# Attention layer on one core: maxima, group products, projections and output halves at other places of a hand-written order

## The chip, the cores and the metric

The kernel runs on one core of one Trainium2 chip. The metric is the device time of one execution in microseconds (us). Before the change three runs gave a median of 2713.43 us (2713.05 to 2715.2). Engines are named as in the profile: PE is TensorE, DVE is VectorE, ACT is ScalarE, POOL is GpSimd, SP issues the DMAs.

## What is computed

Sixteen images of 256 channels and 32x32 = 1024 positions pass through two layers. The change touches the first, self-attention with four heads of 64 channels over the positions of an image:

```python
xn  = group_norm(x, weight, bias)                    # 8 groups of 32 channels
qkv = einsum('oc,bcn->bon', qkv_w, xn) + qkv_b       # q, k, v: 4 heads x 64 rows each
a   = softmax(einsum('bhci,bhcj->bhij', q, k) * sc)  # 1024 x 1024 per head
o   = einsum('bhij,bhcj->bhci', a, v)
y   = x + einsum('oc,bcn->bon', p_w, o) + p_b
```

The second layer (a depthwise convolution, windowed linear attention and two dense layers) follows in the same program, once the first has written its output to memory. Its code is not touched.

## The kernel before, in words

**Tiling.** A tile has 128 partitions. An image is two tiles of 128 channels x 1024 positions. Every factor of a product is split into an upper half, rounded to fp32r, and a lower half, the rest (names that end in _u and _l). So a product needs three matmuls where one would do without the split.

**Slots.** All products except the attention output use one ring of three PSUM slots of 128x1024 (SLOTS = 3). The n-th product of the program goes to slot n modulo 3, and PE may write it only after an engine has taken what the product three places earlier left there. The attention output collects in its own tile, av.

**The order.** The function products0 lists the products of one image. It runs over head h (0 to 3) and block j (0 to 7). At each (h, j) PE first does scores(h, j), four matmuls of 128x512. Then come up to two row_scores of the next head, two matmuls each (L383), of which DVE takes the row maxima (row_max, L695, into neg_max). Then comes whatever tables of numbers put at that (h, j): the values of this image (values, 24 pairs of halves), the query and key products of the coming heads (qk, 12 matmuls), the group means and variances of the coming image (group, tiny), the output projections (project, 6 matmuls). Last comes weigh, six matmuls that multiply the probabilities of two blocks earlier (LAG = 2) with the values: two with the upper half p_u (L425), two more with it (L427), two with the lower half p_l (L430). Each engine walks the same (h, j) grid in its own program, with its own tables, and semaphores tie them together. An engine runs its own list strictly in order. A table entry (h, j, 0) stands ahead of weigh, (h, j, 1) behind it. A pair is two heads: pair 0 is heads 0 and 1, pair 1 heads 2 and 3; what pair 0 finishes is done under head 2 of the same image (index 1 of the tables), what pair 1 finishes under head 0 of the next (index 0).

**Who frees what.** A scores slot is freed by ACT, which takes the exponential (p_f, L566) and then rounds it (p_u, L571). POOL subtracts the two (p_l, L899). A maximum's slot is freed by DVE. When eight maxima are there, PE turns them (turn_max, L397) and DVE writes them into the query tile (place_max, L703). A qk slot is copied by ACT (L544) and freed by DVE (lower_qk, L677). DVE copies a head's output out of av (copy_out, L713), while ACT takes its logarithm there (log_sum, L579) and later the reciprocal (L584). The first weigh of the next head waits for both. DVE then divides the pair's output (divide, L723) and rounds it (upper_out, L717), and POOL subtracts to get the lower half (lower_out, L904) that the projections need. Those are added by DVE to yt (L731 for pair 0, L734 for pair 1). The group norm of the coming image is a chain of DVE instructions (image_stats L745 and L749, group_spread L757 to L764, group_var L770, group_affine L778 to L790). ACT applies it (L596, L604), and POOL makes its lower half (lower_normed, L911).

**Places.** Image 0 and image 15 are written out on their own. The fourteen between are one loop. Image 0 has no values and no projection of an earlier pair. Image 15 has no coming image, so no group products, no qk products under head 2 and no maxima under head 3.

Of the kernel before, what the change touches and what calls it, by code (L numbers as in the profile page):

```python
# [7 lines left out]
F32 = mybir.dt.float32  # L8
F32R = mybir.dt.float32r
ALU = mybir.AluOpType  # L10
# [20 lines left out]
HEADS0 = 4  # L31


MAX_AT = ((0, 1, 2, 3, 3, 4, 5, 7), (2, 2, 3, 3, 4, 5, 5, 6), (0, 0, 1, 2, 2, 3, 4, 5), (1, 2, 2, 3, 3, 4, 5, 5))
TURN_AT = (6, 7, 6, 6)
V_AT = ((0, 2, 0), (0, 2, 0))
QK_AT = {1: ((0, 5, 0), (0, 6, 1)), 0: ((2, 5, 0), (2, 5, 0))}
GROUP_AT = ((0, 5, 0), (0, 7, 1))
PROJ_AT = {1: ((2, 7, 0), (3, 7, 0)), 0: ((0, 7, 1), (1, 5, 1))}
COPY_V_AT = ((0, 2), (0, 2))  # L40
COPY_QK_AT = {1: ((0, 5), (0, 6)), 0: ((2, 5), (2, 5))}
LOW_V_AT = ((0, 2), (0, 2))
LOW_QK_AT = {1: ((0, 5), (0, 6)), 0: ((2, 5), (2, 5))}
ADD_AT = {1: ((3, 0), (3, 6)), 0: ((1, 1), (1, 5))}
STATS_AT = (0, 4)
SPREAD_AT = (0, 5)
VAR_AT = (1, 1)
RSTD_AT = (0, 7)
AFFINE_AT = (1, 1)
NORM_AT = (((1, 3), (1, 3)), ((1, 5), (1, 7)))  # L50
XNL_AT = ((1, 4), (2, 2))
EMPTY_AT = 1
COPY_AT = 2
RECIPROCAL_AT = {1: (2, 2), 0: (0, 2)}
DIVIDE_AT = {1: (2, 4), 0: (0, 3)}
UPPER_AT = {1: (2, 4), 0: (0, 5)}
LOWER_AT = {1: (2, 3), 0: (0, 5)}


def products0(first, last):  # L60

    order = []
    for h in range(HEADS0):
        for j in range(8):
            order.append(("scores", h, j))
            if not (last and h == 3):
                order += [("max", (h + 1) % HEADS0, i) for i in range(8) if MAX_AT[h][i] == j]
                if j == TURN_AT[h]:
                    order.append(("maxT", (h + 1) % HEADS0))
            for at in ((h, j, 0), (h, j, 1)):  # L70
                if not first:
                    order += [("v", u) for u in range(2) if V_AT[u] == at]
                order += [("qk", 1, what) for what in range(2) if QK_AT[1][what] == at]
                if not last:
                    order += [("group", second) for second in (False, True) if GROUP_AT[second] == at]
                    order += [("qk", 0, what) for what in range(2) if QK_AT[0][what] == at]
                order += [("proj", 1, m) for m in range(2) if PROJ_AT[1][m] == at]
                if not first:
# [52 lines left out]
def layer0(nc, x, vectors, qkv_wT, p_wT, y):  # L131
    B, C, N = x.shape
# [14 lines left out]
    with ExitStack() as ctx:  # L147
# [35 lines left out]
        o_n = sb("o_n", [P, N])  # L183
        o_u, o_l = sb("o_u", [P, N], F32R), sb("o_l", [P, N], F32R)
# [144 lines left out]
        def _(pe):  # L329
# [147 lines left out]
            def blocks(b, sl, at, first, last):  # L477
# [3 lines left out]
                for what in range(2):  # L481
                    if QK_AT[1][what] == at:
                        qk(sl, b + 1, 1, what)
                if not last:
                    for second in (False, True):
                        if GROUP_AT[second] == at:
                            group(sl, b + 2, second)
                    for what in range(2):
                        if QK_AT[0][what] == at:
                            qk(sl, b + 2, 0, what)  # L490
# [7 lines left out]
            def image(b, sl, first=False, last=False):  # L498
                for h in range(HEADS0):
                    for j in range(JT):  # L500
                        scores(sl, b, h, j)
                        if not (last and h == 3):
                            for i in range(JT):
                                if MAX_AT[h][i] == j:
                                    row_scores(sl, b, h + 1, i)
                            if j == TURN_AT[h]:
                                turn_max(sl, (h + 1) % HEADS0)
# [162 lines left out]
        def _(dve):  # L670
# [44 lines left out]
            def upper_out(pairs):  # L715
                dve.wait_ge(o_n_ready, pairs)
                nc.vector.tensor_copy(o_u[:], o_n[:]).then_inc(o_u_ready, 1)  # L717
# [7 lines left out]
            def add_projection(sl, at, m, images):  # L725
                dve.wait_ge(x_again, DMA * images)
                it = sl["proj", at, m]
                dve.wait_ge(it.full, it.filled)
                src = it.tile
                if at:  # L730
                    nc.vector.scalar_tensor_tensor(out=yt[:, m, :], in0=src[:], scalar=out_bias[:, m:m + 1],  # L731
                                                   in1=yt[:, m, :], op0=ALU.add, op1=ALU.add).then_inc(it.free, 1)
                else:
                    nc.vector.tensor_tensor(yt[:, m, :], src[:], yt[:, m, :], ALU.add).then_inc(it.free, 1)  # L734
# [105 lines left out]
            def image(b, sl, first=False, last=False):  # L840
                for h in range(HEADS0):
                    for j in range(JT):
                        if j == COPY_AT and not (first and h == 0):
                            copy_out(4 * b + h, (h - 1) % HEADS0)
                        if not (last and h == 3):
                            for i in range(JT):
                                if MAX_AT[h][i] == j:
                                    row_max(sl, (h + 1) % HEADS0, i)
                            if j == TURN_AT[h]:
                                place_max(sl, (h + 1) % HEADS0)  # L850
# [32 lines left out]
            copy_out(4 * B, HEADS0 - 1)  # L883
            divide(2 * B)
            upper_out(2 * B)
            add_projection(tail_slots, 0, 0, B)
            add_projection(tail_slots, 0, 1, B)

# [2 lines left out]
        def _(pool):  # L891
# [10 lines left out]
            def lower_out(pairs):  # L902
                pool.wait_ge(o_u_ready, pairs)
                nc.gpsimd.tensor_tensor(o_l[:], o_n[:], o_u[:].bitcast(F32), ALU.subtract).then_inc(o_l_ready, 1)  # L904
# [47 lines left out]
                                    lower_normed(b + 2, t)  # L952

            for_images(pool, image)
            lower_out(2 * B)

# [874 lines left out]
```

## Time and profile before

| | us |
|---|---|
| runs, median of three | 2713.43 |
| profiled execution | 2712.18 |
| its span | 2710.5 |
| PE busy | 2585.7 (95%) |
| ACT busy | 1959.7 (72%) |
| DVE busy | 1824.9 (67%) |
| POOL busy | 1784.8 (66%) |
| p_l, 512 on POOL | 1228.7 |
| row maxima, 512 on DVE | 612.1 |

Times in the profile count from the start of the span. The 1.68 us between span and device time lie around it. A row of the timeline gives the start, the duration, the engine, the line of the kernel, the operation and its tiles, the number of instructions merged, and in brackets how long the engine was idle ahead of it and who ended that. Matmuls overlap: each of 128x512 is shown for about 0.39 us, while the next starts about 0.23 us behind it. The busy share of PE therefore hides short waits, and the distance from one start to the next shows them.

### The profile page before, as it was taken

The numbers are of one execution on the slowest core, as the hardware profiler recorded it, in microseconds if no ns is written. First come the engines' busy times: TensorE is split into PE (matmuls) and PEld (weight loads), VectorE is DVE, ScalarE is ACT, GpSimd is POOL, SyncE is SP. The second block draws the span as 40 slices with busy tenths as digits, with TensorE's granted clock in tenths as the row PEclk, the third lists the DMA queues.
The fourth block names the chain that finished last, engine by engine and source line by source line (L and its number), as shares of the span: only waits on it lengthen the run. The fifth ranks groups of instructions, "written<-read, shape, count | busy, mean of one in ns | idle before, by whom it ended". The sixth has DMA issues, their size and how long they took to land. (4 is left out here: it accounts for less than half of the span.)

```text
span 2710.5 us, 37238 instructions
## 1 busy us (share of the span) xinstructions
PE 2585.7 (95%) x12200; PEld 2091.0 (77%) x12200; DVE 1824.9 (67%) x2006; ACT 1959.7 (72%) x2152; POOL 1784.8 (66%) x781
## 2 busy tenths in 40 slices
PE   6999999999999999999999999996699999999995
PEld 5777787777878778787787877784578888888884
DVE  6666666666676665756666666662898888888861
ACT  4767767777776777767777676764378888888873
POOL 3768777687776868778687786866154646464633
PEclk9999999999999999999999999998799999999997
DMA  4323323332223423225233242231101010101000
GB/s 109 79 70 94 85 62 92 76 103 77 70 77 73 121 60 87 77 62 130 48 98 80 62 108 70 78 86 49 60 16 63 31 62 31 62 31 62 31 32 31
DMA packets 56145, 189.36 MB, mean 70 GB/s; under 512 B 8099, under 2 KB 10406, under 8 KB 56102
## 3 DMA queue, kind: packets, MB, share of 16 engines
q1 hardware_dynamic: 56102, 188.80, 25.8%
q8 instruction: 25, 0.41, 0.1%
q14 instruction: 18, 0.15, 0.0%
HBM read 54.55 MB, written 33.55 MB: 33 GB/s over the span
## 5 line engine op out<-in xcount | busy, mean ns | idle before, releaser
L899 POOL TENSOR_TENSOR p_l<-p_f,p_u 128x1024 fp32r<-128x1024 f32 x512 | 1228.7, 2408 | 410.3 <-ACT p_u L571 409.3
L695 DVE TENSOR_REDUCE neg_max<-slot 128x1 f32<-128x1024 f32 x512 | 612.1, 1220 | 325.8 <-PE slot L383 323.7
L566 ACT ACTIVATE p_f<-slot 128x1024 f32<-128x1024 f32 x512 | 524.7, 1025 | 333.4 <-PE slot L411 328.8
L571 ACT CAST p_u<-p_f 128x1024 fp32r<-128x1024 f32 x512 | 537.8, 1050 | 16.3
L425 PE MATMUL av<-p_u,v_on 128*128 128x512 f32 x1024 | 332.6, 406 | 5.9 <-ACT rec L579 3.3
L409 PE MATMUL slot<-qry,key 128*128 128x512 f32 x1024 | 323.9, 397 | 1.4 <-DVE qry L703 1.4
L430 PE MATMUL av<-p_l,v_on 128*128 128x512 f32 x1024 | 321.7, 395 | 2.6 <-POOL p_l L899 2.6
L427 PE MATMUL av<-p_u,v_lo 128*128 128x512 f32 x1024 | 322.6, 396 | 0.0
L411 PE MATMUL slot<-qry,key 128*128 128x512 f32 x1024 | 321.0, 394 | 0.0
L1522 DVE SCALAR_TENSOR_TENSOR conv<-y_pad,tap,conv 128x1024 f32<-128x1024 f32 x224 | 288.2, 1287 | 38.6 <-ACT conv L1313 31.0
L383 PE MATMUL slot<-key,qry 128*128 128x512 f32 x1024 | 296.9, 394 | 4.4 <-DVE v_lo L687 3.1
L383 PEld LDWEIGHTS slot<-key,qry 128*128 128x128 f32 x1024 | 192.2, 189 | 52.0 <-DMA key<-qk_l 3.8
L409 PEld LDWEIGHTS slot<-qry,key 128*128 128x128 f32 x1024 | 191.3, 188 | 52.1 <-DVE qry L703 6.9
L430 PEld LDWEIGHTS av<-p_l,v_on 128*128 128x128 f32 x1024 | 191.8, 188 | 50.8 <-POOL p_l L899 3.6
L411 PEld LDWEIGHTS slot<-qry,key 128*128 128x128 f32 x1024 | 192.9, 188 | 46.3
L425 PEld LDWEIGHTS av<-p_u,v_on 128*128 128x128 f32 x1024 | 182.1, 188 | 58.9 <-issue 15.5
L427 PEld LDWEIGHTS av<-p_u,v_lo 128*128 128x128 f32 x1024 | 192.4, 188 | 45.4
L544 ACT ACTIVATE qk_u<-slot,vecs 128x1024 fp32r<-128x1024 f32 x64 | 71.5, 1118 | 118.5 <-PE slot L335 118.5
L677 DVE SCALAR_TENSOR_TENSOR qk_l<-slot,vecs,qk_u 128x1024 fp32r<-128x1024 f32 x64 | 82.2, 1284 | 107.3 <-ACT qk_u L544 107.3
L1756 POOL TENSOR_TENSOR x<-x1wb,x 128x1024 f32<-128x1024 f32 x16 | 37.8, 2366 | 165.5 <-DVE x L1623 165.5
L1756 POOL TENSOR_TENSOR x<-x1wa,x 128x1024 f32<-128x1024 f32 x16 | 37.8, 2365 | 163.1 <-DVE x L1623 163.1
L904 POOL TENSOR_TENSOR o_l<-o_n,o_u 128x1024 fp32r<-128x1024 f32 x32 | 77.0, 2405 | 83.0 <-DVE o_u L717 83.0
(189 smaller groups left out, 4953.3 us busy)
## 6 DMA issues: line engine op xcount, KB each, us to landing
qry<-qk_u SPq DMA_DIRECT2D x128, 256.0 KB, 4.8
key<-qk_u SPq DMA_DIRECT2D x128, 256.0 KB, 3.7
key<-qk_l SPq DMA_DIRECT2D x64, 256.0 KB, 5.1
qry<-qk_l SPq DMA_DIRECT2D x64, 256.0 KB, 3.7
yt<-in_x SPq DMA_DIRECT2D x16, 1024.0 KB, 4.8
layer_out<-yt SPq DMA_DIRECT2D x16, 1024.0 KB, 4.1
y_in<-layer_out SPq DMA_DIRECT2D x16, 1024.0 KB, 4.8
out<-res SPq DMA_DIRECT2D x16, 1024.0 KB, 4.0
```

The source lines that it names most:

```text
L383: mm = nc.tensor.matmul(out[:, n], qry1[:, h % HEADS0, i * P:(i + 1) * P], key1[:, h % HEADS0, n], start=True, stop=True)
L409: nc.tensor.matmul(out[:, n], key1[:, h, jj], qry1[:, h, n], start=True, stop=False)
L411: mm = nc.tensor.matmul(out[:, n], key2[:, s, jj], qry2[:, s, n], start=False, stop=True)
L425: nc.tensor.matmul(av[:, n], upper, p_u[:, r, n], start=(j == 0), stop=False)
L427: nc.tensor.matmul(av[:, n], lower, p_u[:, r, n], start=False, stop=False)
L430: mm = nc.tensor.matmul(av[:, n], upper, p_l[:, r, n], start=False, stop=(j == JT - 1))
L566: nc.scalar.activation(p_f[:, g % WHOLE_RING, :], src[:], ACT.Exp, scale=SCALE).then_inc(it.free, 1)
L571: nc.scalar.copy(p_u[:, g % RING, :], p_f[:, g % WHOLE_RING, :]).then_inc(p_u_ready, 1)
L677: nc.vector.scalar_tensor_tensor(out=qk_l[:, what, :], in0=src[:], scalar=qkv_bias[:, CT * what + pair:CT * what + pair + 1], in1=qk_u[:, ...
L695: nc.vector.tensor_reduce(neg_max[:, i:i + 1], src[:], AX.X, ALU.max, negate=True).then_inc(it.free, 1)
L899: nc.gpsimd.tensor_tensor(p_l[:, g % RING, :], p_f[:, g % WHOLE_RING, :], p_u[:, g % RING, :].bitcast(F32), ALU.subtract).then_inc(p_l_rea ...
L1522: nc.vector.scalar_tensor_tensor(out=image_view(to), in0=y_pad[:, t, dy:dy + SIDE, dx:dx + SIDE], scalar=tap[:, t, 3 * dy + dx:3 * dy + dx ...
```

## The change

The tables get other numbers, and the last lower_out, after image 15, moves from POOL to DVE. No operation is added or dropped in layer 0 apart from that exchange. Two of the table lines, the new lines at the end of the layer, and the ones for the outputs' halves:

```diff
-MAX_AT = ((0, 1, 2, 3, 3, 4, 5, 7), (2, 2, 3, 3, 4, 5, 5, 6), (0, 0, 1, 2, 2, 3, 4, 5), (1, 2, 2, 3, 3, 4, 5, 5))
+MAX_AT = ((0, 0, 1, 1, 2, 3, 3, 7), (2, 2, 3, 4, 4, 5, 6, 6), (0, 0, 1, 2, 2, 3, 3, 4), (1, 2, 2, 3, 3, 4, 5, 5))
...
-DIVIDE_AT = {1: (2, 4), 0: (0, 3)}
+DIVIDE_AT = {1: (2, 3), 0: (0, 4)}
 UPPER_AT = {1: (2, 4), 0: (0, 5)}
-LOWER_AT = {1: (2, 3), 0: (0, 5)}
+LOWER_AT = {1: (2, 2), 0: (0, 4)}
...
             upper_out(2 * B)
+            dve.wait_ge(o_u_ready, 2 * B)
+            nc.vector.tensor_tensor(o_l[:], o_n[:], o_u[:].bitcast(F32), ALU.subtract).then_inc(o_l_ready, 1)
             add_projection(tail_slots, 0, 0, B)
...
             for_images(pool, image)
-            lower_out(2 * B)
```

The other tables in words. The first qk product under head 0 goes from block 5 to block 4, the second from behind weigh to ahead of it at block 6. The first group product goes from block 5 to behind weigh at block 4, the second ahead of weigh at block 7. Statistics and spread are taken at (0, 3) in place of (0, 4) and (0, 5), variance and affine at (0, 7) in place of (1, 1). The four ACT instructions of the norm stand at (1, 3), (1, 5), (1, 6), (1, 7) in place of (1, 3) twice, (1, 5), (1, 7), their lower halves on POOL at (1, 5) and (1, 7) in place of (1, 4) and (2, 2). The turn of head 3's maxima goes from block 6 of head 2 to block 5. The second projection of pair 1 goes from (1, 5) to (1, 7), the first of pair 0 from (2, 7) to (3, 0), and their additions with them.

On DVE, in the loop over the middle images, blocks 3 to 5 of head 0. First the program before: a maximum, the division (o_n<-o_n,rec), the next maximum, the statistics, one more maximum, and the lower half of the first qk product.

```order
L695 TENSOR_REDUCE neg_max<-slot0 128x1
L721 REGISTER_ALU
L723 TENSOR_TENSOR o_n<-o_n,rec 128x1024
L695 TENSOR_REDUCE neg_max<-slot2 128x1
L742 ISA
L745 BN_STATS stats<-xt 128x6 x4
L746 ISA
L749 BN_AGGR mv<-stats 128x2 x2
L693 REGISTER_ALU
L695 TENSOR_REDUCE neg_max<-slot1 128x1
L673 ISA
L677 SCALAR_TENSOR_TENSOR qk_l<-slot2,vecs0,qk_u 128x1024
```

Now the same place in the changed program, from behind its statistics on:

```order
L755 REGISTER_ALU
L757 COPY gmean<-slot2 128x2
L760 TENSOR_TENSOR dev<-mv,gmean 128x2
L761 REGISTER_ALU
L762 TENSOR_TENSOR newton<-dev 128x2
L763 REGISTER_ALU
L764 TENSOR_TENSOR spread<-newton,mv 128x2
L673 ISA
L677 SCALAR_TENSOR_TENSOR qk_l<-slot1,vecs0,qk_u 128x1024
L721 REGISTER_ALU
L723 TENSOR_TENSOR o_n<-o_n,rec 128x1024
L717 CAST o_u<-o_n 128x1024
```

The division stood between two maxima ahead of the first qk product. Now every maximum of this stretch, the spread and the lower half of the first qk product come ahead of it, and the rounding o_u follows it at once.

On POOL, from the start of image 15 to the end of the layer. p_l are the lower halves of the probabilities, o_l those of a pair's output. First before:

```order
L899 TENSOR_TENSOR p_l<-p_f,p_u 128x1024 x6
L904 TENSOR_TENSOR o_l<-o_n,o_u 128x1024
L899 TENSOR_TENSOR p_l<-p_f,p_u 128x1024 x14
L904 TENSOR_TENSOR o_l<-o_n,o_u 128x1024
L899 TENSOR_TENSOR p_l<-p_f,p_u 128x1024 x12
L904 TENSOR_TENSOR o_l<-o_n,o_u 128x1024
```

And changed, where the lines are two further down:

```order
L901 TENSOR_TENSOR p_l<-p_f,p_u 128x1024 x5
L906 TENSOR_TENSOR o_l<-o_n,o_u 128x1024
L901 TENSOR_TENSOR p_l<-p_f,p_u 128x1024 x14
L906 TENSOR_TENSOR o_l<-o_n,o_u 128x1024
L901 TENSOR_TENSOR p_l<-p_f,p_u 128x1024 x13
```

Each o_l stands one p_l earlier in POOL's list: under head 0 behind p_l(0, 4), under head 2 behind p_l(2, 2). The middle images have the same two places. The last o_l is gone from POOL.

## Rows read from the trace of the kernel before

**Rows 1.** Page, part 1: busy time, share of the span, instructions.
```profile
PE 2585.7 (95%) x12200; PEld 2091.0 (77%) x12200; DVE 1824.9 (67%) x2006; ACT 1959.7 (72%) x2152; POOL 1784.8 (66%) x781
```

**Rows 2.** Windows: a middle image, image 15, the layer's tail; PE, PEld, DVE, ACT, POOL, PEclk.
```profile
1070.34:1185.05 114.71, 113.85 (x514) 91.17 (x513) 73.21 (x73) 83.39 (x82) 86.22 (x37) 1.00 0.32 82
...
1757.00:1870.30 113.30, 109.79 (x486) 87.52 (x485) 53.80 (x44) 77.58 (x75) 84.87 (x36) 0.98 0.20 52
1870.30:1884.20 13.90, 5.43 (x13) 3.80 (x12) 5.60 (x5) 2.07 (x2) 2.34 (x1) 0.75 0.00 1
```

**Rows 3.** Timeline of PE, blocks 5 and 6 of head 0, middle image.
```profile
1091.45 0.62 PE L383 MATMUL slot<-key,qry 128*128 128x512 f32 x2
1092.58 0.47 PE L335 MATMUL slot<-xn_u,qkv_u 128*128 128x512 f32 x1 [0.51 <-DVE neg_max L695]
...
1097.58 0.62 PE L411 MATMUL slot<-qry,key 128*128 128x512 f32 x2
1098.32 0.27 PE L397 MATMUL slot<-ident,neg_max 128*8 128x128 f32 x1
```

**Rows 4.** Timeline of DVE, same stretch.
```profile
1088.36 2.95 DVE L723 TENSOR_TENSOR o_n<-o_n,rec 128x1024 f32<-128x1024 f32 x1
1091.23 1.21 DVE L695 TENSOR_REDUCE neg_max<-slot 128x1 f32<-128x1024 f32 x1
...
1096.89 1.28 DVE L677 SCALAR_TENSOR_TENSOR qk_l<-slot,vecs,qk_u 128x1024 fp32r<-128x1024 f32 x1 [0.54 <-ACT qk_u L544]
```

**Rows 5.** Timeline of POOL and ACT, same stretch.
```profile
1087.82 2.41 POOL L899 TENSOR_TENSOR p_l<-p_f,p_u 128x1024 fp32r<-128x1024 f32 x1 [5.63 <-ACT p_u L571]
...
1098.32 1.03 ACT L566 ACTIVATE p_f<-slot 128x1024 f32<-128x1024 f32 x1 [1.47 <-PE slot L411]
1099.38 1.05 ACT L571 CAST p_u<-p_f 128x1024 fp32r<-128x1024 f32 x1
```

**Rows 6.** Line L695, the maxima: who waited for it, us and times.
```profile
  PE slot L335: 7.6, 15
```

**Rows 7.** Line L723, the division: durations min/median/max in ns.
```profile
L723 DVE TENSOR_TENSOR o_n<-o_n,rec x32: 1226/2947/3198, 114.3 to 1873.0; 128x1024 f32<-128x1024 f32 x32
```

**Rows 8.** Timeline, head 1 of the middle image: DVE's affine chain, PE.
```profile
1107.17 1.39 DVE L778 TENSOR_TENSOR newton<-rstd 128x2 f32<-128x2 f32 x1 [0.51 <-ACT rstd L591]
1109.57 0.16 DVE L790 TENSOR_TENSOR gn_c<-vecs,newton 128x2 f32<-128x2 f32 x1
1114.17 0.73 PE L425 MATMUL av<-p_u,v_on 128*128 128x512 f32 x2 [0.24 <-ACT rec L579]
```

**Rows 9.** Timeline of image 0: DVE's affine chain, POOL, PE.
```profile
76.55 2.39 DVE L786 TENSOR_TENSOR gn_a<-dev,vecs 128x2 f32<-128x2 f32 x1
76.51 4.75 POOL L899 TENSOR_TENSOR p_l<-p_f,p_u 128x1024 fp32r<-128x1024 f32 x2 [0.61 <-ACT p_u L571]
82.64 0.73 PE L425 MATMUL av<-p_u,v_on 128*128 128x512 f32 x2 [1.60 <-DVE o_n L713]
```

**Rows 10.** Timeline of image 15, head 2: POOL, then PE.
```profile
1835.65 2.40 POOL L904 TENSOR_TENSOR o_l<-o_n,o_u 128x1024 fp32r<-128x1024 f32 x1 [1.89 <-DVE o_u L717]
1838.01 9.39 POOL L899 TENSOR_TENSOR p_l<-p_f,p_u 128x1024 fp32r<-128x1024 f32 x4
1840.42 0.74 PE L430 MATMUL av<-p_l,v_on 128*128 128x512 f32 x2 [2.00 <-POOL p_l L899]
1842.29 0.63 PE L335 MATMUL slot<-o_u,pw_u 128*128 128x512 f32 x1
1842.71 0.63 PE L335 MATMUL slot<-o_l,pw_u 128*128 128x512 f32 x1
```

**Rows 11.** Timeline of the layer's tail, all engines.
```profile
1873.03 1.23 DVE L723 TENSOR_TENSOR o_n<-o_n,rec 128x1024 f32<-128x1024 f32 x1 [1.35 <-ACT rec L584]
1875.07 2.34 POOL L904 TENSOR_TENSOR o_l<-o_n,o_u 128x1024 fp32r<-128x1024 f32 x1 [5.44 <-DVE o_u L717]
1877.46 0.80 PE L335 MATMUL slot<-o_u,pw_u 128*128 128x512 f32 x1 [7.04 <-POOL o_l L904]
```

More of the change, by code:

```diff
@@ L31 @@
 HEADS0 = 4
-MAX_AT = ((0, 1, 2, 3, 3, 4, 5, 7), (2, 2, 3, 3, 4, 5, 5, 6), (0, 0, 1, 2, 2, 3, 4, 5), (1, 2, 2, 3, 3, 4, 5, 5))
-TURN_AT = (6, 7, 6, 6)
+MAX_AT = ((0, 0, 1, 1, 2, 3, 3, 7), (2, 2, 3, 4, 4, 5, 6, 6), (0, 0, 1, 2, 2, 3, 3, 4), (1, 2, 2, 3, 3, 4, 5, 5))
+TURN_AT = (6, 7, 5, 6)
 V_AT = ((0, 2, 0), (0, 2, 0))
-QK_AT = {1: ((0, 5, 0), (0, 6, 1)), 0: ((2, 5, 0), (2, 5, 0))}
-GROUP_AT = ((0, 5, 0), (0, 7, 1))
-PROJ_AT = {1: ((2, 7, 0), (3, 7, 0)), 0: ((0, 7, 1), (1, 5, 1))}
+QK_AT = {1: ((0, 4, 0), (0, 6, 0)), 0: ((2, 5, 0), (2, 5, 0))}
+GROUP_AT = ((0, 4, 1), (0, 7, 0))
+PROJ_AT = {1: ((3, 0, 1), (3, 7, 0)), 0: ((0, 7, 1), (1, 7, 0))}
 COPY_V_AT = ((0, 2), (0, 2))
-COPY_QK_AT = {1: ((0, 5), (0, 6)), 0: ((2, 5), (2, 5))}
+COPY_QK_AT = {1: ((0, 4), (0, 6)), 0: ((2, 5), (2, 5))}
 LOW_V_AT = ((0, 2), (0, 2))
[L43 to L47, printed above, removed]
+LOW_QK_AT = {1: ((0, 4), (0, 6)), 0: ((2, 7), (2, 7))}
+ADD_AT = {1: ((2, 7), (3, 7)), 0: ((1, 0), (1, 7))}
+STATS_AT = (0, 3)
+SPREAD_AT = (0, 3)
+VAR_AT = (0, 7)
 RSTD_AT = (0, 7)
-AFFINE_AT = (1, 1)
-NORM_AT = (((1, 3), (1, 3)), ((1, 5), (1, 7)))
-XNL_AT = ((1, 4), (2, 2))
+AFFINE_AT = (0, 7)
+NORM_AT = (((1, 3), (1, 5)), ((1, 6), (1, 7)))
+XNL_AT = ((1, 5), (1, 7))
 EMPTY_AT = 1
```

## The prediction, made before the changed kernel ran

> **What bounds the kernel now.** I read the page's busy shares first: PE is busy 95% of the span, no other engine above 72% [rows 1]. Then the windows by stage: a middle image takes 114.71 us, of which PE is busy 113.85, at the full clock; ACT has 83.39, POOL 86.22 and DVE 73.21 [rows 2]. So layer 0 is bound by PE, and work moved on the other engines counts only where PE waits for it. PE's busy time hides short waits, so the third view is its timeline, read by starts. Two matmuls of 128x512 are shown as 0.62 us where one is 0.39, so one starts every 0.23 us: a scores group is 0.93 us, a maximum 0.47, a weigh or a projection 1.40, a qk product 2.79. With that pitch two waits show under head 0 [rows 3]. The maximum at 1091.45 should be followed at 1091.92; the qk product starts at 1092.58, 0.66 late, and its first matmul lasts 0.47 in place of 0.39, which puts the next 0.08 later. That is 0.74 us. The turn of the maxima should start at 1098.05 and starts at 1098.32, 0.27 late.
>
> Why they wait: the qk product takes the slot of a maximum that DVE reads only at 1091.23, since the division started ahead of it at 1088.36 and took 2.95 us [rows 4]. PE waited for a maximum in this way 15 times, 7.6 us of idle time in all [rows 6], once in each image with values. The turn takes the slot of the first qk product, which DVE frees at 1098.17 [rows 4]. A third wait, in head 1, is for the logarithm on ACT: 0.24 us shown, about 0.5 by starts [rows 8].
>
> The division is dear because of POOL. It starts 0.54 us behind a p_l of 2.41 us, and ends at 1091.31, 1.08 us behind that p_l's end [rows 4, 5]. Over 32 divisions the shortest took 1.23, the median 2.95 and the longest 3.20 us [rows 7]; the short one is the tail's, where POOL is idle [rows 11].
>
> **The change, part by part.** I name products by head and block and count time from an event on PE.
>
> *The first wait goes.* The division now stands behind the two last maxima, the spread and the lower half of the qk product. The qk product needs the maximum whose slot it takes: PE gives it 0.47 + 1.40 + 0.93 = 2.8 us before the qk product, and DVE takes it at once, in 1.2. Nothing is left of 0.74 us, 15 times: 11.1 us.
>
> *The second goes.* The turn now takes the slot of the first group product, which DVE's gmean copy frees long before. 0.27 us, 14 times: 3.8 us.
>
> *What is late next.* DVE stands still in the spread until the first group product is there, with the qk lower half queued behind it, and scores(0, 6) wants that slot. Take scores(0, 5) as 0. The group product is complete at about +0.15, four small operations at 0.20 each (five fit between 1108.56 and 1109.57 [rows 8]) end at +0.95, and the lower half of 1.28 [rows 4] at +2.2; scores(0, 6) is due at 0.93 + 1.40 = +2.3. A margin of 0.1 is no margin. I take 0.1 us a middle image, 1.4 us in all; bounds 0 and 0.5 each.
>
> *o_l ahead of p_l(0, 5).* POOL now stands at lower_out until o_u comes, with p_l(0, 5) behind it. From the same zero: the lower half ends at +2.2, the division at +3.4; o_l starts 0.81 behind a division's end [rows 11], so it ends at +6.6 and p_l(0, 5) at +9.0. PE has scores, weigh, scores, turn, qk, weigh, scores, maximum and group first and wants p_l(0, 5) two thirds into the next weigh, at +10.3. It hides with 1.3 us to spare, because POOL, with p_l(0, 4) done, waits and leaves the division at 1.23. At 2.95 it would be 0.4 us late, 14 times, 5.6 us; this is the upper bound.
>
> *o_l ahead of p_l(2, 3).* Zero is scores(2, 3). DVE ends the sixth and seventh maxima at about +4.0, the division at +5.2, the eighth maximum at +6.35; o_l starts 0.81 later, ends at +9.55, and p_l(2, 3) at +11.9. In a middle image two qk products, 5.6 us, stand ahead of the weigh that wants it, due at +13.6. In image 15 there are none, and it is due at +8.0: PE waits 3.9 us. Before, it waited 2.00 us there for the same reason, one block later [rows 10]. I charge the difference, 1.8 us, since PE ran at half clock after the old wait too (starts 0.42 apart [rows 10]); if the longer wait costs twice as much slow time, 1.7 us more; if head 3 absorbs some, 0.5 in all.
>
> *The norm's chain.* The affine now comes at (0, 7), ahead of the addition that frees the slot of scores(1, 2). Same zero as in head 0: scores(0, 7) starts at +7.65, its exponential 1.21 later (0.74 behind its second pair, which starts 0.47 behind the first), the rounding ends at +10.95 [rows 3, 5], rstd is there at +11.45. POOL then has p_l(0, 6) and p_l(0, 7) back to back until +13.7, so the first operation waits, as it did before with 1.39 us [rows 8]. The others take 1.2, the chain ends at +14.9 and the addition at +16.1. PE wants the slot at +16.8. It hides, by 0.7 us. The norm's ACT and POOL parts lie at 83 and 86 of 115 us [rows 2]; spread over four blocks they delay no weigh by my count. I value them at nothing, bounds -0.5 and +0.5 us an image: if exponentials in head 1 ran late, their weigh would.
>
> *The projections, additions, SP.* They are issued one or two blocks later. The store and load of yt wait for the second addition, 4 us later than before, and have half an image before the next use: nothing. No DMA is added. The lower halves of the second pair's qk products keep their order on DVE, so their copies start when they did: nothing.
>
> *Image 0* has no division and no values. In its head 1, PE waited 1.60 us for a copy behind the affine chain, where one small operation took 2.39 us beside POOL [rows 9]. The chain is as tight after the change. I take a gain of 0.5 us, between a loss of 0.5 and a gain of 2.5, one such stall.
>
> *The tail.* With POOL idle the subtraction on DVE is priced by the division there, same shape, both inputs in SBUF: 1.23 against 2.34 us on POOL [rows 11]. PE waits for nothing else: 1.1 us, bounds 0 and 1.2.
>
> Sum: -11.1 - 3.8 + 1.4 + 1.8 - 0.5 - 1.1 = -13.3 us on 2712.18, the profiled execution's own time (span 2710.5 and 1.68 around it), gives 2698.9. The median of the runs lies 1.25 above the profiled execution, so 2700.1 us.
>
> **The rule beside it.** The rows say that the division pays for POOL's running operation and not for its own size. The Trainium skill ("SBUF — State Buffer", Who interferes with whom) says why: a VectorE instruction with two SBUF inputs and a GpSimd instruction that reads SBUF exclude each other for the whole instruction, and "Issue order, not op shape, decides who blocks." By that rule the division is short wherever POOL stands still, and the trace agrees with 1.23 against 2.95 us. If length followed the operation alone, the 5.6 us above would be lost and the time would be 2705.7.
>
> **Rivals.**
> *The affine chain meets POOL (slower).* Place: DVE between +13.7 and +15.5 in head 0. The gap is 0.65 us: p_l(1, 0) can start at +15.55, when scores(1, 0), due at +12.15, has gone through ACT. If one small operation starts behind that p_l, it waits 2.4 us, as in image 0 [rows 9]. The addition then ends near +19.2, scores(1, 2) comes 2.4 us late, and 0.5 of that is covered by the wait for the logarithm that is there already: 1.9 us, 14 times, 27 us. That gives 2727. Against it: in the middle image before, only the first of the seven was long [rows 8]. The same page's rule is the mechanism of this rival too.
> *The waits come back elsewhere.* Margins of 0.1 us at scores(0, 6), at the second group product and at the turn of head 1, whose last two maxima now both stand in block 6. At 0.7 to 1.4 us an image in place of 0.1, 8 to 18 us return: 2708 to 2718, which a measurement does not tell from no change.
> *More goes than I count.* The logarithm's wait in head 1 might go too, 0.5 us, 14 times, and image 0 lose a stall: 7 + 2 us, 2691. Blocks 0 to 2 of head 1 keep their order on PE and ACT, which speaks against it.
>
> **How the numbers follow.** My sum, from 2693 to 2707 with its own bounds: 0.70. More goes, below 2693: 0.09. Waits come back, 2708 to 2718: 0.13. The affine chain: 0.08. A measurement of this kernel tells about 0.2%, 5.4 us, from no change, so the border is 2708.0: faster 0.79, same 0.13, slower 0.08. The range runs from 2690, where the third rival lies, to 2711, the near part of the second.
>
> **What would show it.** Right: in a middle image the period from one image to the next falls from 114.71 to about 113.8; no wait of PE L335 for a maximum under head 0; most divisions near 1.23 us; the PE wait in head 1 stays at 0.24. In image 15 the wait for p_l under head 2 grows from 2.0 to near 3.9 us. In the tail the last subtraction stands on DVE with 1.2 us. Wrong: divisions at 2.9 us with PE waiting for p_l at (0, 7); several operations of the affine chain at 2.4 us and PE waiting for DVE's yt; or a period that has not fallen.

## The result: 2691.8 us, 21.9 us faster, and the profile after

Four runs of each kernel gave a median of 2691.81 us (2689.83 to 2692.68) after and 2713.75 (2713.05 to 2715.2) before, a ratio of 0.9911 with a 95% interval of 0.9897 to 0.9926. A second set gave 2691.86 against 2714.03 (0.9918, 0.9902 to 0.9933). By the profiled executions it is 2712.18 to 2689.83, -22.35 us; the forecast was -13.3, a time of 2700.1. The measured time lies inside the range of 2690 to 2711, close to its lower end, but below the 2693 us where the sum's own bounds end, and nearest to the rival "more goes than I count" (2691), which had a chance of 0.09.

The page of the changed kernel, part 1, answers to [rows 1]:

```profile
PE 2572.4 (96%) x12200; PEld 2093.6 (78%) x12200; DVE 1786.5 (66%) x2007; ACT 1960.1 (73%) x2152; POOL 1777.4 (66%) x780
```

DVE lost 38 us of busy time. It is no work: the 32 divisions took 94.6 us before and 39.0 after, 55.5 less, and small operations of the norm's chain, which now wait longer beside a p_l of POOL, took about 15 more, and the added subtraction 1.2. The windows of the changed kernel answer to [rows 2] and have its columns: a middle image, image 15 up to its last scores group, and the tail from there to just behind the start of the projection's last matmul.

```profile
945.63:1058.89 113.26, 112.98 (x513) 91.40 (x512) 70.56 (x73) 83.40 (x82) 85.81 (x37) 1.00 0.33 83
...
1738.49:1844.10 105.61, 101.11 (x453) 81.64 (x452) 49.40 (x43) 73.67 (x72) 77.28 (x33) 0.98 0.21 55
1844.10:1860.90 16.80, 11.28 (x41) 8.47 (x39) 6.88 (x6) 5.06 (x5) 5.90 (x3) 0.80 0.00 0
```

In the kernel before the last two stages, cut at the same events (in [rows 2] they are cut a little otherwise):

```profile
1758.47:1863.72 105.25, 101.74 (x452) 81.38 (x451) 51.31 (x43) 73.53 (x72) 77.53 (x33) 0.98 0.22 56
1863.72:1882.59 18.87, 11.83 (x41) 8.79 (x39) 5.66 (x5) 5.07 (x5) 8.25 (x4) 0.82 0.00 0
```

ACT and POOL do in a middle image what they did before (83.40 and 85.81 us, against 83.39 and 86.22). The time came from PE's waits. Here is where the 22.35 us came from, by the first matmul of each image and stage in the two traces:

| stretch | before | after | difference |
|---|---|---|---|
| images 1 to 14 | 1605.83 | 1585.75 | -20.08 (14 x 1.43) |
| start and image 0 (of which image 0: 107.95, then 108.38) | 152.64 | 152.74 | +0.1 |
| image 15 to its last scores | 105.25 | 105.61 | +0.35 |
| last scores to the projection's last matmul | 18.87 | 16.80 | -2.07 |
| layer 2, not touched | 821.81 | 821.17 | -0.65 |

The forecast of the first line was 14 x 0.91 = 12.7 us (the fifteenth of its first term lies in image 15), so this line holds 7.3 us of the 9.05 us that were missed.

What the change says shows in one line. The division (L723) in the changed kernel, durations in ns, answers to [rows 7]:

```profile
L723 DVE TENSOR_TENSOR o_n<-o_n,rec x32: 1215/1215/1332, 112.7 to 1853.0; 128x1024 f32<-128x1024 f32 x32
```

The median fell from 2947 to 1215 ns and the longest from 3198 to 1332. All 32 are short now. DVE and POOL under head 0 of that middle image in the changed kernel:

```profile
969.31 0.16 DVE L757 COPY gmean<-slot 128x2 f32<-128x2 f32 x1 [1.93 <-PE slot L345]
...
970.09 1.28 DVE L677 SCALAR_TENSOR_TENSOR qk_l<-slot,vecs,qk_u 128x1024 fp32r<-128x1024 f32 x1
971.29 1.22 DVE L723 TENSOR_TENSOR o_n<-o_n,rec 128x1024 f32<-128x1024 f32 x1
...
980.45 2.36 DVE L778 TENSOR_TENSOR newton<-rstd 128x2 f32<-128x2 f32 x1 [0.80 <-ACT rstd L591]
...
983.84 0.16 DVE L790 TENSOR_TENSOR gn_c<-vecs,newton 128x2 f32<-128x2 f32 x1
...
973.31 2.41 POOL L906 TENSOR_TENSOR o_l<-o_n,o_u 128x1024 fp32r<-128x1024 f32 x1 [3.65 <-DVE o_u L717]
...
984.66 2.40 POOL L901 TENSOR_TENSOR p_l<-p_f,p_u 128x1024 fp32r<-128x1024 f32 x1 [1.87 <-ACT p_u L571]
```

POOL stands at o_l for 3.65 us, until 973.31, so the division at 971.29 finds it idle. The affine chain is the last point to read: its first operation waits for POOL (2.36 us), the others take 0.16, it ends at 984.00, and p_l(1, 0) starts at 984.66. That is the gap of 0.65 us of the prediction, to 0.01, and it held in all fourteen middle images (0.53 to 0.69 us).

### The profile page after: what moved, and what is told of

Its sections match the earlier page's. It is cut to its first block and busy times, and to the rows that moved or that the text cites. A ratio compares the mean times of both kernels' runs of the same rounds, so it can differ in the third digit from the quotient of the medians.

```text
span 2688.1 us, 37294 instructions
## 1 busy us (share of the span) xinstructions
PE 2572.4 (96%) x12200; PEld 2093.6 (78%) x12200; DVE 1786.5 (66%) x2007; ACT 1960.1 (73%) x2152; POOL 1777.4 (66%) x780
## 5 line engine op out<-in xcount | busy, mean ns | idle before, releaser
L695 DVE TENSOR_REDUCE neg_max<-slot 128x1 f32<-128x1024 f32 x512 | 608.6, 1221 | 254.1 <-PE slot L383 250.4
L430 PE MATMUL av<-p_l,v_on 128*128 128x512 f32 x1024 | 322.2, 396 | 3.5 <-POOL p_l L901 3.5
L383 PE MATMUL slot<-key,qry 128*128 128x512 f32 x1024 | 288.7, 394 | 4.1 <-DVE v_lo L687 3.1
L430 PEld LDWEIGHTS av<-p_l,v_on 128*128 128x128 f32 x1024 | 192.3, 188 | 51.8 <-POOL p_l L901 4.5
L731 DVE SCALAR_TENSOR_TENSOR yt<-slot,out_bias,yt 128x1024 f32<-128x1024 f32 x32 | 41.1, 1284 | 173.9 <-PE slot L335 173.9
```

The source lines that it names most:

```text
L383: mm = nc.tensor.matmul(out[:, n], qry1[:, h % HEADS0, i * P:(i + 1) * P], key1[:, h % HEADS0, n], start=True, stop=True)
L430: mm = nc.tensor.matmul(av[:, n], upper, p_l[:, r, n], start=False, stop=(j == JT - 1))
L695: nc.vector.tensor_reduce(neg_max[:, i:i + 1], src[:], AX.X, ALU.max, negate=True).then_inc(it.free, 1)
```

## The experiments

Each changes one thing in the program before or in the changed one, and ran once (11 and 12 excepted). Single times hold noise of some microseconds: the program before, run once beside them, took 2715.94, 2721.75 and 2722.51 us. So I compare the period of the middle images in the trace, from one image's first matmul to the next's: 114.69 us before, 113.26 after. "Late" of a matmul means later than 0.23 us behind the start ahead of it.

### 1. The division alone

```diff
-DIVIDE_AT = {1: (2, 4), 0: (0, 3)}
+DIVIDE_AT = {1: (2, 4), 0: (0, 4)}
```

> The kernel before with the division of pair 1 at (0, 4) in place of (0, 3), nothing else. Theory A (the move of the division is what removed the 0.74 us wait): the wait of the first qk product for a maximum goes, but the division now stands, beside a busy POOL and so 2.4 to 3 us long, ahead of the last maximum of block 5 and the qk lower half, and the turn of the maxima waits for those: period of a middle image between 114.0 and 116.0 us, no clear gain. Theory B (the order on PE removed it): the same, since PE's order is untouched. If the period falls to 113.9 or less, the division alone was the cause.

Measured: 2701.9 us in one run, period 113.95, 0.74 less. A middle image, by the columns of [rows 2], and the division:

```profile
955.00:1068.95 113.95, 113.54 (x514) 91.31 (x513) 71.71 (x73) 83.40 (x83) 86.73 (x37) 1.00 0.32 83
...
L723 DVE TENSOR_TENSOR o_n<-o_n,rec x32: 1212/1370/3198, 114.0 to 1860.1; 128x1024 f32<-128x1024 f32 x32
```

One block later the division finds POOL idle (1.34 us in head 0; those of head 2, not moved, stay long), and the maximum behind it is in time. So the whole first term, 0.74 us, is bought by this one number. I had expected that the turn of the maxima would then be later and the period between 114.0 and 116.0; the turn was hardly later than before (0.31 us in place of 0.28, and 0.08 + 0.10 at the two matmuls behind it, as before). That expectation missed.

### 2. The qk product and its followers alone, division where it was

```diff
-QK_AT = {1: ((0, 5, 0), (0, 6, 1)), 0: ((2, 5, 0), (2, 5, 0))}
-GROUP_AT = ((0, 5, 0), (0, 7, 1))
+QK_AT = {1: ((0, 4, 0), (0, 6, 1)), 0: ((2, 5, 0), (2, 5, 0))}
+GROUP_AT = ((0, 4, 1), (0, 7, 1))
...
-COPY_QK_AT = {1: ((0, 5), (0, 6)), 0: ((2, 5), (2, 5))}
+COPY_QK_AT = {1: ((0, 4), (0, 6)), 0: ((2, 5), (2, 5))}
...
-STATS_AT = (0, 4)
+STATS_AT = (0, 3)
```

(LOW_QK_AT in the same way as COPY_QK_AT.)

> The kernel before with the first qk product one block earlier (0, 4), the first group product behind weigh there, and copy, lower half and statistics moved with them; the division stays at (0, 3). Theory A: DVE still reads a maximum only behind the division, so PE waits for it, 0.5 to 0.7 us, at the product that takes its slot; period 114.2 to 114.6 us. Theory B: the qk product now takes the slot of a maximum read ahead of the division, the turn no longer takes the slot of the qk product, and both waits go: period 113.4 to 113.7 us.

Measured: 2745.99 us, periods 116.4 to 117.7. DVE, then PE, in this kernel:

```profile
991.95 2.46 DVE L745 BATCH_NORM_STATS2 stats<-xt 128x6 f32<-128x512 f32 x4
...
994.79 3.42 DVE L723 TENSOR_TENSOR o_n<-o_n,rec 128x1024 f32<-128x1024 f32 x1
998.13 1.21 DVE L695 TENSOR_REDUCE neg_max<-slot 128x1 f32<-128x1024 f32 x1
...
999.40 0.72 PE L409 MATMUL slot<-qry,key 128*128 128x512 f32 x2 [2.19 <-DVE neg_max L695]
```

Both theories had a period of 114.6 at most, so both missed. Without the division's move the edit does not bring the gain; it costs 1.7 us and more in each image. The run does not tell how much of that is the product's, since the statistics moved ahead of the division too, and 2.46 and 3.42 us now stand ahead of one maximum.

### 3. The second projection alone

```diff
-PROJ_AT = {1: ((2, 7, 0), (3, 7, 0)), 0: ((0, 7, 1), (1, 5, 1))}
+PROJ_AT = {1: ((2, 7, 0), (3, 7, 0)), 0: ((0, 7, 1), (1, 7, 0))}
...
-ADD_AT = {1: ((3, 0), (3, 6)), 0: ((1, 1), (1, 5))}
+ADD_AT = {1: ((3, 0), (3, 6)), 0: ((1, 1), (1, 7))}
```

> The kernel before with the second projection of pair 1 and its addition at (1, 7) in place of (1, 5), nothing else. Theory C (the projection between turn and weigh gives DVE time to place the maxima before the next head): the three late starts at the end of head 1 and start of head 2, 0.26 us together, fall to 0.09: period 114.69 to about 114.5 us, 2.4 us in all. Rival (it is worth nothing, as I had forecast): period unchanged within 0.03 us.

Measured: 2709.73 us, period 114.49, 0.20 less. PE at the end of head 1 (with DVE's write of the maxima into the query tile, and PE's weight load, which waits for it), first in the kernel before, then PE in this one:

```profile
1015.37 0.71 PE L425 MATMUL av<-p_u,v_on 128*128 128x512 f32 x2
...
1016.39 0.63 PE L430 MATMUL av<-p_l,v_on 128*128 128x512 f32 x2
1016.92 0.73 PE L409 MATMUL slot<-qry,key 128*128 128x512 f32 x2
...
1015.65 1.22 DVE L703 TENSOR_TENSOR qry<-slot,ident 8x1024 fp32r<-8x1024 f32 x1 [1.21 <-PE slot L397]
...
1016.92 0.30 PEld L409 LDWEIGHTS slot<-qry,key 128*128 128x128 f32 x2 [0.34 <-DVE qry L703]
```

```profile
1013.22 0.27 PE L397 MATMUL slot<-ident,neg_max 128*8 128x128 f32 x1
1013.24 0.48 PE L335 MATMUL slot<-o_u,pw_u 128*128 128x512 f32 x1
...
1015.66 0.63 PE L430 MATMUL av<-p_l,v_on 128*128 128x512 f32 x2
1016.13 0.63 PE L409 MATMUL slot<-qry,key 128*128 128x512 f32 x2
```

Before, from L430 to the scores is 0.53 us where two matmuls take 0.47, and the pair lasts 0.73 in place of 0.63: scores(2, 0) waited 0.07 us for the query tile that DVE writes behind the turn, and its second matmul started 0.10 late. With the projection between the turn and the weigh, there are 1.4 us more for DVE's work, and both are gone. The forecast had this edit at nothing.

### 4. The changed kernel with the division one block earlier

```diff
-DIVIDE_AT = {1: (2, 3), 0: (0, 4)}
+DIVIDE_AT = {1: (2, 3), 0: (0, 3)}
```

> The changed kernel with the division of pair 1 back at (0, 3), where it stands behind the spread and ahead of the qk lower half. POOL stands still there, so it lasts 1.2 us. Theory of the margin: scores(0, 6) wants the slot of the qk lower half, which is now 1.2 us later than with a margin of about 0.1: a new wait of 0.9 to 1.2 us, period 113.27 to about 114.3 us. Rival (the lower half has slack I do not see): period stays within 0.1 us.

Measured: 2705.86 us, period 114.36 (+1.09). PE, then DVE:

```profile
979.98 0.62 PE L430 MATMUL av<-p_l,v_on 128*128 128x512 f32 x2
981.46 0.72 PE L409 MATMUL slot<-qry,key 128*128 128x512 f32 x2 [0.86 <-DVE qk_l L677]
...
978.99 1.22 DVE L723 TENSOR_TENSOR o_n<-o_n,rec 128x1024 f32<-128x1024 f32 x1
980.13 1.28 DVE L677 SCALAR_TENSOR_TENSOR qk_l<-slot,vecs,qk_u 128x1024 fp32r<-128x1024 f32 x1
```

The next scores should start 0.47 behind L430 and start 1.48 behind it, 1.02 late: scores(0, 6) does wait for the lower half of the qk product, as soon as one more operation of 1.2 us stands ahead of that. So the margin at this place is under 1.2 us, as forecast. In the changed kernel it is just enough: in the image shown above, the lower half starts at 970.09 and is done at 971.37, and scores(0, 6) start at 971.54.

### 5. The changed kernel with the lower halves one block later

```diff
-LOWER_AT = {1: (2, 2), 0: (0, 4)}
+LOWER_AT = {1: (2, 3), 0: (0, 5)}
```

> The changed kernel with both lower_out of a pair back one block, at (0, 5) and (2, 3). Theory D (the division is short because POOL, stuck at lower_out, stands still): under head 2 p_l(2, 3) now runs when the division starts, so the divisions there go back to about 3 us, under head 0 they stay at 1.2 to 1.4; the middle period stays within 0.1 us of 113.27, since both have cover. In image 15 the wait for a p_l under head 2 falls from 3.46 to between 2.0 and 3.0 us. Rival (the division is short for another reason, such as the order on DVE): all divisions stay near 1.2 us.

Measured: 2710.14 us, period 114.60 (+1.34), all of it in head 2 (29.42 us against 28.05). POOL, DVE and PE there, in this kernel:

```profile
1028.05 2.41 POOL L901 TENSOR_TENSOR p_l<-p_f,p_u 128x1024 fp32r<-128x1024 f32 x1 [0.27 <-ACT p_u L571]
...
1028.47 3.07 DVE L723 TENSOR_TENSOR o_n<-o_n,rec 128x1024 f32<-128x1024 f32 x1
1031.46 1.21 DVE L695 TENSOR_REDUCE neg_max<-slot 128x1 f32<-128x1024 f32 x1
...
1032.78 0.27 PE L397 MATMUL slot<-ident,neg_max 128*8 128x128 f32 x1 [1.04 <-issue]
```

In the changed kernel the same division takes 1.22 us, because POOL stands 3.77 us at o_l:

```profile
1018.81 1.22 DVE L723 TENSOR_TENSOR o_n<-o_n,rec 128x1024 f32<-128x1024 f32 x1
...
1021.84 2.40 POOL L906 TENSOR_TENSOR o_l<-o_n,o_u 128x1024 fp32r<-128x1024 f32 x1 [3.77 <-DVE o_u L717]
```

The durations came as expected, the period did not: I had it within 0.1 us. In image 15 the wait for p_l fell to 1.84 us, where I had 2.0 to 3.0. The long division delays the eighth maximum and with it the turn, which PE reaches only 1.2 us later. LOWER_AT is thus worth 1.3 us an image in the changed kernel, though no work of PE hangs on o_l there: the wait of POOL is what it buys.

### 6. The changed kernel with the last lower half back on POOL

```diff
-            dve.wait_ge(o_u_ready, 2 * B)
-            nc.vector.tensor_tensor(o_l[:], o_n[:], o_u[:].bitcast(F32), ALU.subtract).then_inc(o_l_ready, 1)
...
+            lower_out(2 * B)
```

> The changed kernel with the last lower_out back on POOL. My forecast priced the exchange at 1.1 us. The tail (last weigh to start of layer 1) went from 18.87 to 16.80 us, 2.07 less. Theory E (1.1 is the exchange, the other 1.0 an earlier start of the division and a shorter stretch at half clock that came with another phase): the tail is 17.5 to 18.3 us here. Rival (the exchange is worth all 2.07): 18.9 us.

Measured: 2695.18 us, the middle period unchanged at 113.25. The tail of this kernel, then that of the changed one, which answers to [rows 11]:

```profile
1853.93 1.22 DVE L723 TENSOR_TENSOR o_n<-o_n,rec 128x1024 f32<-128x1024 f32 x1 [0.99 <-ACT rec L584]
...
1855.96 2.34 POOL L904 TENSOR_TENSOR o_l<-o_n,o_u 128x1024 fp32r<-128x1024 f32 x1 [5.07 <-DVE o_u L717]
1858.36 0.80 PE L335 MATMUL slot<-o_u,pw_u 128*128 128x512 f32 x1 [6.67 <-POOL o_l L904]
```

```profile
1853.03 1.23 DVE L723 TENSOR_TENSOR o_n<-o_n,rec 128x1024 f32<-128x1024 f32 x1 [0.98 <-ACT rec L584]
1855.01 1.23 DVE L887 TENSOR_TENSOR o_l<-o_n,o_u 128x1024 fp32r<-128x1024 f32 x1
1856.29 0.79 PE L335 MATMUL slot<-o_u,pw_u 128*128 128x512 f32 x1 [5.52 <-DVE o_l L887]
```

From the division to the projection it is 4.43 us with POOL and 3.26 with DVE, 1.17 less for the exchange. Before, it was also 4.43 [rows 11]. The tail of this kernel is 17.7 us by the table's measure, as expected. The rest of the tail's 2.07 us is not the exchange. 0.37 of it is that DVE was idle 0.98 us ahead of the division in place of 1.35, which this kernel has too. The rest, 0.53, is the clock: the twelve projection matmuls start at half clock, 0.43 us apart, and in the changed kernel the last ones at full clock again:

```profile
1859.45 0.63 PE L335 MATMUL slot<-o_l,pw_u 128*128 128x512 f32 x1
1859.87 0.50 PE L335 MATMUL slot<-o_u,pw_l 128*128 128x512 f32 x1
1860.21 0.40 PE L335 MATMUL slot<-o_u,pw_u 128*128 128x512 f32 x1
```

In the kernel before, all stay about 0.43 apart to the last. This is not the work of the shorter wait ahead of them. From the first of the twelve starts to the last it was 4.86 us before and 4.38 in the changed kernel, but 4.13 in this kernel, with the long wait of 6.67 us, and 4.86 with the last subtraction on DVE in the kernel of 5. Over all the runs it was 4.0 to 4.9 us with either engine.

### 7. The changed kernel, lower half later in image 15 alone

```diff
-                                if LOWER_AT[pair] == (h, j):
+                                if ((2, 4) if last and pair else LOWER_AT[pair]) == (h, j):
```

> The changed kernel, but in image 15 alone the lower_out under head 2 stands two blocks later, at (2, 4), behind p_l(2, 4). Theory F (o_l ahead of p_l costs PE 3.46 us and then eight or nine matmuls at half clock there, because no qk product covers it): the wait falls to about 0.9 us, no matmul of image 15 ahead of its tail runs at half clock, and image 15 gets 3.5 to 4.5 us shorter. Rival (head 3, where POOL is busy throughout, is behind anyway and takes the gain back): under 1.5 us shorter.

Image 15 of the changed kernel, under head 2, POOL then PE, answers to [rows 10]:

```profile
1813.75 2.38 POOL L906 TENSOR_TENSOR o_l<-o_n,o_u 128x1024 fp32r<-128x1024 f32 x1 [4.02 <-DVE o_u L717]
...
1818.48 0.73 PE L430 MATMUL av<-p_l,v_on 128*128 128x512 f32 x2 [3.46 <-POOL p_l L901]
...
1819.82 1.05 PE L411 MATMUL slot<-qry,key 128*128 128x512 f32 x2
```

Measured: 2688.17 us; head 2 of image 15 takes 24.39 us in place of 27.64. The 3.46 us wait is gone, and so is the stretch at half clock behind it (the pair at 1819.82 lasts 1.05 us in place of 0.63). I had expected 3.5 to 4.5 us off image 15; it was 3.2. What is left there is a turn 1.18 us late and a weigh 0.73 us late. The wait that the forecast charged for is real, and the earlier o_l, which pays in the middle images, costs 3.2 us in this one.

### 8. The changed kernel with the old maxima under head 0

```diff
-MAX_AT = ((0, 0, 1, 1, 2, 3, 3, 7), ...
+MAX_AT = ((0, 1, 2, 3, 3, 4, 5, 7), ...
```

> The changed kernel with the row of MAX_AT for head 0 as before, so that the fifth to seventh maxima of the next head come one or two blocks later. Theory G (the maxima had to move for the division and the spread to move): DVE reads the maximum of block 4 only behind the spread, scores(0, 5) takes its slot, and PE waits 1 to 2.5 us there: period 114.3 to 116 us. Rival (the place of the maxima is worth nothing by itself): period within 0.15 us of 113.27.

Measured: 2732.34 us, periods 115.7 to 117.0, head 0 38.14 us against 35.64. DVE, then PE:

```profile
989.71 0.16 DVE L757 COPY gmean<-slot 128x2 f32<-128x2 f32 x1 [2.39 <-PE slot L345]
...
990.37 1.22 DVE L695 TENSOR_REDUCE neg_max<-slot 128x1 f32<-128x1024 f32 x1
...
991.64 0.72 PE L409 MATMUL slot<-qry,key 128*128 128x512 f32 x2 [1.97 <-DVE neg_max L695]
```

The maximum stands in DVE's list behind the copy of the group product and waits 2.39 us with it. PE's wait of 1.97 us is as expected; the period is at or above the upper end of the 114.3 to 116 that I had. The new row of maxima is what the earlier spread needs; whether it would bring anything by itself in the program before, no run tells.

### 9. The changed kernel, affine chain later in image 0 alone

```diff
-                            if (h, j) == AFFINE_AT:
+                            if (h, j) == ((1, 2) if first else AFFINE_AT):
```

> The changed kernel, but in image 0 alone the affine chain on DVE stands at (1, 2), behind the copy of the head's output and two maxima, in place of (0, 7). Theory H (the 2.46 us that PE waits for that copy in image 0, and the half clock behind it, come from the chain, two of whose small operations wait 2.3 us each for POOL): the wait goes, up to 1 us comes back because ACT's norm at (1, 3) and the next maxima stand behind the chain, and image 0 gets 1.5 to 3.8 us shorter (108.4 to 108.9 before). Rival (the chain only moves the wait to ACT's norm and the weigh behind it): under 0.7 us shorter.

Image 0 of the changed kernel, which answers to [rows 9]: two small operations, each behind a p_l of POOL, and PE behind them.

```profile
75.78 2.36 DVE L788 TENSOR_TENSOR newton<-gmean,gn_a 128x2 f32<-128x2 f32 x1
78.18 2.29 DVE L790 TENSOR_TENSOR gn_c<-vecs,newton 128x2 f32<-128x2 f32 x1
81.66 1.17 PE L425 MATMUL av<-p_u,v_on 128*128 128x512 f32 x2 [2.46 <-DVE o_n L713]
```

One of the two long operations of the same chain in this kernel (the other took 2.21 us):

```profile
82.59 2.37 DVE L782 TENSOR_SCALAR newton<-dev 128x2 f32<-128x2 f32 x1
```

Measured: 2699.42 us. Image 0 took 108.01 us in place of 108.38, not the 2 and more that I had expected to gain. That difference is nothing to build on: in six runs the changed kernel's code for image 0 took 107.60 to 109.00. The trace shows that the wait ahead of the copy went, and that PE came to a scores product for a maximum 2.92 us late behind the chain, at (1, 4). The rival stands nearer than my theory. The whole is 9.6 us above the changed kernel's profiled execution, and that is layer 2, not touched: 831.1 us in place of 821.2, with 97 us at half clock in place of 77.

### 10. Three parts on the program before

The edits of 1 and 3 and the last lower half on DVE, in the program before.

> The kernel before with three of the edits together: the division of pair 1 at (0, 4), the second projection of pair 1 and its addition at (1, 7), the last lower_out on DVE. Alone the first two took the middle period from 114.69 to 113.95 and 114.49. If they add up: 113.75 us, and the last matmul before the tail's projection to that projection 5.9 us in place of 7.1 to 7.4. What is then left to 113.26, 0.49 us, is the late turn of head 1's maxima (0.49 by its three late starts in the kernel before, 0.09 in the changed one) and small change. Rival (the two share a wait): 113.95.

Measured: 2696.09 us, period 113.75. 114.69 - 0.74 - 0.20 = 113.75: the two parts add up to 0.01 us. What is left to 113.26, 0.49 us, belongs to the other places. The trace of this kernel has the turn under head 0 late by 0.31 us and the two starts behind it by 0.08 and 0.10; the changed kernel has 0.09 of these.

### 11 and 12. The changed kernel again, and with edit 7, timed together

> The changed kernel once more, unedited, as the partner of the next one on the same chip. Expected against the kernel before: 0.990 to 0.993, middle period 113.25 us.

> The kernel of the earlier look in which image 15 alone has its lower_out under head 2 at (2, 4), now timed. In the trace image 15's head 2 was 3.25 us shorter than in the changed kernel (24.39 against 27.64). Theory F: the whole program is 2.5 to 4 us shorter than the changed kernel, so 0.9890 to 0.9915 against the kernel before, below the changed kernel by about 0.0012. Rival (the second layer's clock takes it back): no difference between the two.

Measured in five runs each on one chip: 2691.86 us (2690.32 to 2694.74) and 2688.31 (2686.31 to 2689.99), against 2714.03 before in nine. Edit 7 takes 3.5 us off, as the 3.2 us in image 15 say; the two sets do not overlap, though by only 0.33 us, and its ratio to the program before is 0.9904 (0.989 to 0.9919). It is the fastest of the versions that ran.

## Why the prediction was right, and where it was wrong

The sum was 9.05 us too small: it had -13.3 us where the profiled executions have -22.35, and a period that falls by 0.91 us where it fell by 1.43. The step that failed is the term "The projections, additions, SP … nothing". It was put at nothing by who uses the results and by the DMAs, and not by what PE does at the new place; it was worth 2.4 us, the largest single miss. Beside it one term was sized too small (the turn, 1.5 us) and one loss was charged that did not come (scores(0, 6), 1.4 us).

**The first wait: right.** 0.74 us an image was forecast from the starts in [rows 3], and the division's move alone took exactly that (1), as the forecast's reason said: DVE was behind, by a division that paid for POOL's running p_l [rows 4, 5]. The rule that was put beside it, of the Trainium skill ("SBUF — State Buffer", Who interferes with whom), is that a VectorE instruction with two SBUF inputs and a GpSimd instruction that reads SBUF lock each other out for the whole of one. The runs agree: the same division of 128x1024 took 1.22 us with POOL idle and 2.9 to 3.4 beside it (the kernel before, 2, 5). It was also right that a POOL that waits at o_l does not hold up the division, so that the place of o_l keeps it short (5), and that p_l(0, 5) then hides.

**"The second goes … 0.27 us": right mechanism, term too small.** The turn no longer waits for DVE. But I counted only the gap ahead of the turn. Its followers were late too. Behind the turn at 1098.32 [rows 3], in the kernel before, and behind the turn of the changed kernel's image shown above:

```profile
1098.43 0.73 PE L425 MATMUL av<-p_u,v_on 128*128 128x512 f32 x2
...
972.49 0.48 PE L335 MATMUL slot<-xn_u,qkv_u 128*128 128x512 f32 x1
```

In the kernel before, the first matmul behind the turn started 0.11 us behind it where 0.03 is usual, and the next one 0.10 late. With the 0.28 us of the turn itself (mean of the middle images) that makes 0.46 us, of which 0.09 is left after. The term was 0.38, not 0.27: 1.5 us more over 14 images. For the first wait I had counted the 0.08 us at the second matmul; at the turn I left the same thing out, though the pair's length stands in the timeline.

**"I take 0.1 us a middle image" at scores(0, 6): nothing came.** No start there is late. The group product's own small waits (0.08 + 0.09) were in the program before as well and stayed. The lower half was done 0.17 us ahead of the scores, near the forecast's 0.1, and that was enough; run 4 shows the wait that comes when it is not. So the 1.4 us charged here did not come.

**"The projections, additions, SP … nothing": wrong, the step that failed.** I looked at who uses what the projection makes, and not at what it stands between. At (1, 7) it lies between the turn of the maxima and the weigh, and hides DVE's place_max, for which scores(2, 0) had waited 0.07 + 0.10 us. Run 3 has 0.20 us of the period for this edit alone, and in the changed kernel 0.17 us of late starts are gone at this place. Over 14 images that is 2.4 us from the late starts, or 2.8 from the period of run 3, which nothing in my sum held.

**What else the period holds.** 0.74 + 0.38 + 0.17 = 1.29 of the 1.43 us. 0.06 more is the first weigh behind the values, which started late before and does not after. The last 0.08 is spread over starts too small to name. The 0.49 us between run 10 and the changed kernel were taken apart in the trace only; no run has the turn's part by itself.

**Image 15: the wait right, a little too dear.** Forecast was a wait near 3.9 us in place of 2.0, as POOL stands at o_l with p_l(2, 3) behind it; it is 3.46, and PE runs at half clock behind it as it did before [rows 10]. Image 15 lost 0.35 us up to its last scores, where the forecast had +1.8 for this wait and -0.74 for its first term, +1.06 together. Head by head, head 0 gained 0.90 us and the longer wait cost 1.3. Run 7 removes the cause and with it 3.2 us.

**The affine chain: right, with 0.66 us to spare.** This was the rival on the slower side, at 27 us. In each middle image the first operation is long (2.35 to 2.41 us), and none stands behind p_l(1, 0). Image 0 shows the mechanism where the margin fails (9).

**Head 1's wait for the logarithm: right.** It is still there (0.43 + 0.10 us late). So the rival "more goes than I count" had the time but not the mechanism: it needed this wait to go, and what went was the turn's second half and the end of head 1.

**Image 0: no gain seen.** Forecast -0.5, bounds -2.5 to +0.5; measured +0.1 with the start, and +0.43 for the image itself, which is inside what the same code varies by (107.60 to 109.00 us). "As tight after the change" was right. The prediction counted one small operation that met POOL before the change. There were two, of 2.39 and 2.29 us, and there are two after, behind a first one of 2.12 us in place of 1.48; PE waits 2.46 us in place of 1.60.

**The tail: exchange right, the rest not counted.** The exchange is worth 1.17 us (run 6), forecast 1.1. The 0.9 us more of the table are 0.37 us ahead of the division, which has one of two values from run to run, and 0.53 us of half clock in the projection, which differs by as much between runs whichever engine subtracts (6). So neither is shown to come from the change.

**Layer 2: not in the sum.** It is not touched and took 0.65 us less. Over the runs it took 820.8 to 825.0 us, and 831.1 once, and the long ones had the most time at half clock. Those are 0.15% of the whole, and 0.4% once, and any forecast of one profiled execution has this noise.

The misses of the sum: 1.5 (turn) + 2.4 (projection) + 1.4 (scores(0, 6)) + 2.0 (values and the rest) = 7.3 us in the middle images; with 0.7 in image 15, 1.0 in the tail, 0.65 in layer 2 and -0.6 in image 0 they make the 9.05 us. Those of the middle images are, but for the 1.4, small gains at places where PE's starts were late by about 0.1 us or less, and all have one sign. I had bounded the edits "at nothing" one by one and left no room for several small ones on the same side; that the time lies in the range is luck, since only the third rival had put the low end there, and its mechanism did not come.

## What to carry to other kernels

Where one engine is busy 95% or more, take its starts, not its idle gaps: sum every start that is later than the pitch, over one period, and ask of each edit which of these it touches. Here the starts late by 0.06 us or more made 2.9 us of a 114.7 us image before and 1.6 after, and those at the qk product, the turn and the end of head 1 explain the gain. An edit that moves a piece of PE work costs or gives by what it comes to stand between, here a turn and the product that reads its result; and an order tuned for the middle of a loop is worth another look in its last pass, where 3.5 us were left lying.

## What the runs showed of the hardware

- **A short wait costs more than it shows.** A matmul group that starts right behind a released wait, or behind a tiny matmul, starts its second matmul 0.07 to 0.10 us late (pairs of 0.71 to 0.73 us in place of 0.63), also where the profile shows no idle time ahead of the first. Behind a turn that is part of the turn's own price: its follower starts 0.03 us behind it, so the two together come to 0.11 us. With the waits themselves, a middle image before had 21 starts late by 0.06 us or more, 18 of them by 0.06 to 0.11.
- **The small operations pay the same as the large ones.** An operation on 128x2 elements took up to 2.4 us beside a p_l of POOL and 0.16 otherwise (9). It was so for one TENSOR_SCALAR too, with one tensor input (2.37 us).
- **A waiting POOL is worth something.** POOL at a semaphore for 3.65 us let a division pass in 1.22 us. Placing an instruction that must wait anyway ahead of one that could run made a middle image 1.3 us faster (5).
- **The hand-over from ACT to the division** in the tail took 0.11 or 0.47 us, from run to run, with the same code. Why was not found.
- **Half clock in a part that was not touched.** Layer 2 had 71 to 84 us at half clock in most runs and 97 in one, where it took 10 us longer. No run tells what sets it.
